# A four-layer graph network on one core: GpSimd's sums one group further ahead, and group 0 of the attention normed by ACT's root and VectorE

### What does this kernel compute?

```python
x = layernorm(x + L0(x, adj))   # two graph convolutions, then LSTMs over windows of 1, 2, 3 and 4 nodes
x = layernorm(x + L1(x, adj))   # A_hat @ x, W1, batch norm, relu, W2, batch norm
x = layernorm(x + L2(x, adj))   # edge attention: Q and V products, scores, softmax over edges, W_out
x = layernorm(x + L3(x, adj))   # three adj * adj convolutions
# layernorm: (x - mean) / sqrt(var + 1e-5)
```

### What does the change do?

In `l1_first` GpSimd makes the sum of group g + 3 after the power of group g, and the sums ahead of the loop are moved accordingly; VectorE's add of group 1 moves to an earlier cell of the LSTM. In the attention's start group 0 gets its root from ACT (Sqrt) and VectorE (reciprocal) and its norm from VectorE; ACT norms groups 1 and 3 in place of 0, 2 and 4; ACT's norm, and VectorE's small product before it (`below`), stand a slot later or further down in the slot; GpSimd's power of a group there no longer waits for the same group's added epsilon by a count that includes group 0.

```diff
@@ front, gpsimd
                         l1.total(pool, 4)
+                        l1.total(pool, 5)
                     if (c.p, c.i, c.s, c.q) == (*END, SKIPS - 1, 1):
                         l1.roots(pool, 3)
-                        l1.total(pool, 5)
+                        l1.total(pool, 6)
...
                     l1.roots(pool, g)
-                    if g + 2 < NG:
-                        l1.total(pool, g + 2)
+                    if g + 3 < NG:
+                        l1.total(pool, g + 3)
@@ front, vector
                             l1.add(v, 0)
+                        if here == (1, 0):
+                            l1.add(v, 1)
...
-                        if g:
+                        if g > 1:
                             l1.add(v, g)
@@ l2_l3
-        ON_ACT = (0, 2, 4)
+        ON_ACT = (1, 3)
@@ l2_l3, gpsimd, normalise(g)
-                    root_rows(nc, pool, mv, power, g, gathered, guarded, ready)
+                    if g == 0:
+                        return
+                    root_rows(nc, pool, mv, power, g, gathered, guarded, ready, behind=1)
                     if g in ON_ACT:
                         return
@@ l2_l3, scalar, slot(i): z, then
-                    if i - 2 in ON_ACT:
-                        g = i - 2
-                        act.wait_ge(lowered_a, ON_ACT.index(g) + 1)
-                        for b, x in enumerate(group4(X[:, g, :])):
...
+                    if i == 1:
+
+                        act.wait_ge(made, 2)
+                        act.wait_ge(gathered, 1)
+                        nc.scalar.activation(mv[:, 0:GB, 1], mv[:, 0:GB, 1], ACT.Sqrt, bias=guard[:, 0:1]).then_inc(rooted0, 1)
                     if live(i, 6):
...
                         take_hi(nc, xt[:, u, HI, :], ps[:, 0, :]).then_inc(thi, 1)
+                    if i - 2 in ON_ACT:
+                        g = i - 2
+                        act.wait_ge(lowered_a, on_act(g) + 1)
+                        for b, x in enumerate(group4(X[:, g, :])):
...
@@ l2_l3, vector, slot(i): add of group i - 1, then
+                    if i == 2:
+
+                        v.wait_ge(rooted0, 1)
+                        nc.vector.reciprocal(mv[:, 0:GB, 1], mv[:, 0:GB, 1]).then_inc(inverse0, 1)
+                        v.wait_ge(inverse0, 1)
+                        for b, x in enumerate(group4(X[:, 0, :])):
+                            last = nc.vector.tensor_scalar(x, x, mv[:, b, 0:1], mv[:, b, 1:2], ALU.subtract, ALU.mult)
+                        last.then_inc(normed_v, 1)
                     if live(i, 3):
                         v.wait_ge(thi, i - 2)
                         take_lo(nc, xt[:, u, LO, :], ps[:, 0, :], xt[:, u, HI, :]).then_inc(tlo, 1)
+                    if i - 2 in ON_ACT:
+                        c = slice((i - 2) * GB, (i - 1) * GB)
+                        v.wait_ge(ready, i - 2)
+                        nc.vector.scalar_tensor_tensor(out=below[:, c], in0=mv[:, c, 0], scalar=-1.0, in1=mv[:, c, 1],
+                                                       op0=ALU.mult, op1=ALU.mult).then_inc(lowered_a, 1)
...
-                    if i - 1 in ON_ACT:
-                        c = slice((i - 1) * GB, i * GB)
-                        v.wait_ge(ready, i)
...
```

More of the change, by code:

```diff
@@ L869, in gather_rows, with root_rows @@
     last.then_inc(gathered, 1)
-def root_rows(nc, pool, mv, power, g, gathered, guarded, ready):
+def root_rows(nc, pool, mv, power, g, gathered, guarded, ready, behind=0):
     pool.wait_ge(gathered, g + 1)
@@ L876, in root_rows @@
     nc.gpsimd.tensor_scalar(var, var, EPS_NORM, None, ALU.add).then_inc(guarded, 1)
-    pool.wait_ge(guarded, g + 1)
+    pool.wait_ge(guarded, g + 1 - behind)
     nc.gpsimd.tensor_tensor(var, var, power[:, :], ALU.pow).then_inc(ready, 1)
@@ L1136, in l2_l3 @@
         power = sb("d_power", [128, GB])
+        guard = sb("d_guard", [128, 1])
         X = m.X[:, :, :].rearrange("p (g b) d -> p g (b d)", b=GB)
@@ L1143, in l2_l3 @@
         SUM_BANK, OUT_BANK = 6, 5
+        rooted0, inverse0, normed_v = [sem(f"d_{n}") for n in ("rooted0", "inverse0", "normed_v")]
         made, scaled, back, added, counted, gathered, guarded, ready, centred, normed, lowered_a, normed_a = [
@@ L1160, in l2_l3, with on_act, on_pool @@
         SLOTS = L3 + NG + L3_DEPTH
-        ON_ACT = (0, 2, 4)
+        ON_ACT = (1, 3)
+        def on_act(g):
+            return len([n for n in ON_ACT if n < g])
+        def on_pool(g):
+            return g - 1 - on_act(g)
         with nc.Block() as block:
@@ L1176, in normalise @@
                     nc.gpsimd.tensor_tensor(x2, x2, mean, ALU.subtract).then_inc(centred, 1)
-                    pool.wait_ge(centred, g + 1 - len([n for n in ON_ACT if n < g]))
-                    pool.wait_ge(ready, g + 1)
+                    pool.wait_ge(centred, on_pool(g + 1))
+                    pool.wait_ge(ready, g)
                     nc.gpsimd.tensor_tensor(x2, x2, rstd, ALU.mult).then_inc(normed, 1)
+                nc.gpsimd.memset(guard[:, :], EPS_NORM).then_inc(made, 1)
                 nc.gpsimd.memset(power[:, :], -0.5).then_inc(made, 1)
-                pool.wait_ge(made, 1)
+                pool.wait_ge(made, 2)
                 for i in range(SLOTS):
@@ L1216, in slot @@
                     if live(i, 3):
-                        on_act = len([n for n in ON_ACT if n <= i - 3])
-                        wait(pe, normed, i - 2 - on_act)
-                        wait(pe, normed_a, on_act)
+                        pe.wait_ge(normed_v, 1)
+                        wait(pe, normed, on_pool(i - 2))
+                        wait(pe, normed_a, on_act(i - 2))
                         wait(pe, tlo, i - 3)
@@ L1301, in slot @@
                                              scale=m.bn2[:, 0:1]).then_inc(scaled, 1)
-                    if i - 2 in ON_ACT:
-                        g = i - 2
-                        act.wait_ge(lowered_a, ON_ACT.index(g) + 1)
-                        for b, x in enumerate(group4(X[:, g, :])):
-                            n = g * GB + b
-                            last = nc.scalar.activation(x, x, ACT.Identity, bias=below[:, n:n + 1], scale=mv[:, n, 1:2])
-                        last.then_inc(normed_a, 1)
+                    if i == 1:
+                        act.wait_ge(made, 2)
+                        act.wait_ge(gathered, 1)
+                        nc.scalar.activation(mv[:, 0:GB, 1], mv[:, 0:GB, 1], ACT.Sqrt, bias=guard[:, 0:1]).then_inc(rooted0, 1)
                     if live(i, 6):
@@ L1316, in slot @@
                         take_hi(nc, xt[:, u, HI, :], ps[:, 0, :]).then_inc(thi, 1)
+                    if i - 2 in ON_ACT:
+                        g = i - 2
+                        act.wait_ge(lowered_a, on_act(g) + 1)
+                        for b, x in enumerate(group4(X[:, g, :])):
+                            n = g * GB + b
+                            last = nc.scalar.activation(x, x, ACT.Identity, bias=below[:, n:n + 1], scale=mv[:, n, 1:2])
+                        last.then_inc(normed_a, 1)
                     if live(i, 4):
@@ L1410, in slot @@
                         take_lo(nc, q[:, parity, LO, :, :], qvp[:, :, Q_, :], q[:, parity, HI, :, :]).then_inc(qvlo, 1)
-                    if i - 1 in ON_ACT:
-                        c = slice((i - 1) * GB, i * GB)
-                        v.wait_ge(ready, i)
-                        nc.vector.scalar_tensor_tensor(out=below[:, c], in0=mv[:, c, 0], scalar=-1.0, in1=mv[:, c, 1],
-                                                       op0=ALU.mult, op1=ALU.mult).then_inc(lowered_a, 1)
                     for k in range(2):
```

### What did one profiled run look like?

One profiled execution on the slowest core, in us unless ns is written; L12 is line 12 of the kernel. 1 busy time (PEld: TensorE's weight loads), 2 busy tenths in 40 slices (PEclk: granted clock), 3 DMA queues, 4 the chain that ended last, 5 costly groups with the idle time before them and its releaser, 6 DMA issues. The chain is left out here.

```text
span 809.3 us, 12360 instructions
## 1 busy us (share of the span) xinstructions
PE 749.6 (93%) x4589; PEld 638.1 (79%) x4589; DVE 533.3 (66%) x1380; ACT 465.1 (57%) x822; POOL 210.6 (26%) x263
## 2 busy tenths in 40 slices
PE   6999999999999999897956898999899999999995
PEld 5899978889998877563425776888799999999894
DVE  2899766767777798997665787798324343434444
ACT  1666677667676658776845776255553434344431
POOL 2344422121110142861004675133100101010101
PEclk9999999999999999998987999999899999999998
DMA  5221080000000000000000000000000000000001
GB/s 162 71 77 58 14 236 2 0 1 1 1 1 1 1 0 2 1 0 1 0 0 1 1 2 1 1 2 0 2 1 14 14 27 14 27 14 27 14 26 41
DMA packets 16780, 17.40 MB, mean 22 GB/s; under 512 B 1616, under 2 KB 11472, under 8 KB 16720
## 3 DMA queue, kind: packets, MB, share of 16 engines
q1 hardware_dynamic: 16720, 16.61, 7.0%
HBM read 12.41 MB, written 4.19 MB: 21 GB/s over the span
## 5 line engine op out<-in xcount | busy, mean ns | idle before, releaser
L755 ACT ACTIVATE gates<-ps,lbias 128x512 f32<-128x512 f32 (+1 forms) x252 | 147.9, 636 | 15.7 <-PE ps L112 12.1
L368 POOL TENSOR_TENSOR H<-hf,H 128x512 fp32r<-128x512 f32 (+1 forms) x36 | 50.0, 1390 | 185.1 <-DVE H L537 185.0
L110 PE MATMUL ps<-H,lstm 128*128 128x512 f32 (+1 forms) x252 | 94.3, 374 | 2.2 <-DVE X L980 1.8
L1557 ACT ACTIVATE f_h<-ps 128x512 f32<-128x512 f32 x96 | 57.4, 598 | 64.9 <-PE ps L112 62.0
L112 PE MATMUL ps<-H,lstm 128*128 128x512 f32 (+1 forms) x252 | 92.7, 368 | 0.0
L111 PE MATMUL ps<-H,lstm 128*128 128x512 f32 (+1 forms) x252 | 92.6, 368 | 0.0
L746 ACT ACTIVATE tanc<-cell 128x512 f32<-128x512 f32 (+1 forms) x72 | 41.9, 582 | 67.6 <-DVE cell L598 56.4
L131 DVE TENSOR_TENSOR f_a<-ps,f_a 128x512 fp32r<-128x512 f32 x32 | 22.1, 692 | 86.7 <-ACT f_a L124 86.7
L531 DVE TENSOR_TENSOR hf<-gates,tanc 128x512 f32<-128x512 f32 (+1 forms) x72 | 47.7, 663 | 38.5 <-ACT tanc L746 28.5
L1520 PE MATMUL ps<-whole,f_h 128*128 128x128 f32 x512 | 59.9, 275 | 0.7 <-ACT f_h L1557 0.7
L1520 PEld LDWEIGHTS ps<-whole,f_h 128*128 128x128 f32 x512 | 58.5, 192 | 1.1 <-ACT f_h L1557 1.1
(11 more groups left out here) (226 smaller groups left out, 1876.1 us busy)
## 6 DMA issues: line engine op xcount, KB each, us to landing
fc<-in_xt SPq DMA_DIRECT2D x16, 256.0 KB, 2.7
out<-f_res SPq DMA_DIRECT2D x32, 128.0 KB, 1.9
lraw<-in_lstm_w SPq DMA_DIRECT2D x8, 256.0 KB, 3.0
late_raw<-in_late_w SPq DMA_DIRECT2D x8, 96.0 KB, 3.1
whole<-in_whole_w SPq DMA_DIRECT2D x1, 576.0 KB, 3.9
gnn<-in_gnn_w SPq DMA_DIRECT2D x1, 192.0 KB, 2.4
row_i<-in_src SPq DMA_DIRECT2D x1, 128.0 KB, 3.5
bg0b<-in_bg SPq DMA_DIRECT2D x1, 64.0 KB, 3.2
```

The costliest lines, as they stand in the source:

```text
L110: nc.tensor.matmul(out, wh, xh, start=start, stop=False)
L368: nc.gpsimd.tensor_tensor(lo_, cols(c, hf[:, c.q, 0:c.n]), f32(hi_), ALU.subtract).then_inc(H_done, 1)
L755: nc.scalar.activation(gates[:, c.q, g, 0:c.n], ps[:, 4 * c.q + g, 0:c.n], ACT.Tanh if g == 2 else ACT.Sigmoid, bias=m.lbias[:, col:col + ...
L1557: nc.scalar.activation(BUF[s][:, k, :], ps[:, BANK[s][k], :], ACT.Relu).then_inc(hi[s], 1)
```

### How long did it take before?

| | |
|---|---|
| time, median of 3 runs (lowest to highest) | 809.42 us (807.18 to 811.12) |
| profiled execution: time, span | 811.01 us, 809.3 us |
| busy: PE, DVE, ACT, POOL | 749.6, 533.3, 465.1, 210.6 us |
| stretch 332 to 357 us (first stage of L1): PE, DVE, ACT, POOL busy | 25.00, 24.52, 24.14, 20.31 us of 25.00 |
| stretch 417 to 448 us (start of the attention): PE, DVE, ACT, POOL busy | 18.86, 17.04, 17.35, 10.54 us of 31.00, granted clock 0.72 |
| stretch 448 to 485 us (attention, settled): PE, DVE, ACT, POOL busy | 34.04, 29.68, 26.32, 27.13 us of 37.00, granted clock 1.00 |

### What did the forecast say?

It took the attention's start to be bound by a relay of VectorE, GpSimd, ACT and TensorE. 2.6, 1.7 and 1.1 us gave 5.4 there; with the first normalisation about 5.6, so 803.8 us, range 801.0 to 808.0.

### What happened to the run time?

Run time went down by 0.88%.

The changed kernel takes 801.78 us (median of 5 runs, 800.9 to 802.83) against 809.42 us before (5 runs, 806.92 to 811.12): ratio 0.9912, interval 0.9890 to 0.9933, 7.6 us faster. The profiled execution took 800.9 us, its span is 799.2 us.

What follows compares the result with a forecast made beforehand.

Steps and rivals of the forecast that it cites:

- Group 4 off ACT: Attention's start: with group 4's norm on GpSimd, its slot falls from 7.16 us to the settled loop's 4.53, gaining 2.6 us.
- Groups 0 and 2 off ACT: Attention's start: copies begin about when the product ends, 1.7 us; group 0's root on ACT, norm on VectorE, 1.1 us earlier.
- way to the other side: Attention's start: ACT waits for group 3's root, VectorE's add is held, TensorE stays at half clock; 5.4 us eaten, 810.5 us.
- the forecast's 5.4 us: Attention's start: 2.6 us from group 4, 1.7 from group 2 and 1.1 from group 0, all on the chain.
- The first normalisation: GpSimd's last sum no longer beside a VectorE norm: 1.85 us becomes 1.10, of which 0.2 to 0.7 us counts.
- TensorE's 3.38 us wait: First normalisation: GpSimd's earlier sum removes this TensorE idle time, but VectorE has no gaps from there on, so nothing is counted.

### Why was the prediction right in its sum, in part by luck, and wrong in two steps?

The forecast was 803.8 us, a gain of 5.6 us; measured were 801.78 us and 7.6 us. The main cause of the gain is the attention's start: with that part alone the kernel took 804.58 us, 4.4 us less than the kernel before in the same series (808.96 us). In the traces, the time from the first z (the batch norm that opens the attention) to q's low part of the third group (the last copy of that group's Q and V product) falls from 30.07 to 26.31 us, 3.8 us.

The traces put 6.0 us of work on the change. The forecast came near that partly by luck: its term for groups 0 and 2 was 1.6 us too large, and 1.3 us that it left out, in the LSTM, nearly made up for it.

**Group 4 off ACT, forecast 2.6 us: right.** In program order ACT stood before its copies, waited 1.98 us for a root and normed for 1.65 us. The step from the second group's q low part to the third's was 7.08 us where the settled loop takes 4.53 (the forecast's 7.16 us mixed two views). After the change it is 4.52. With nothing but group 4's norm moved from ACT to GpSimd the time from the first z to the third group's q low part fell by 2.5 us, and the kernel took 805.63 us beside 808.96.

**Groups 0 and 2 off ACT, forecast 1.7 + 1.1 us: mis-sized.** The forecast was that the copies behind the first Q and V product would begin 2.8 us earlier. Counted from the first z they begin 0.6 us earlier (432.80 - 417.96 = 14.84 us before, 428.73 - 414.45 = 14.28 us after), and at the second group's q low part 1.2 us are left (22.99 to 21.79 us). Three things are in this:

- Group 2 came off ACT as forecast: before, the copies began 1.45 us after the product ended, now right at its end.
- Group 0's norm did end 1.5 us earlier after the first z (423.74 + 1.65 - 417.96 = 7.4 us before, 419.24 + 1.11 - 414.45 = 5.9 us after), but the product started only 0.4 us earlier (11.7 to 11.3 us). It stands in TensorE's order behind the transpose of the second group, and that one waited 1.69 us for the second group's norm, now on ACT, which ended 10.5 us after the first z (423.30 + 1.65 - 414.45), where before it ended on GpSimd after 11.2 us (429.20 - 417.96).
- The product itself ran at half clock: 2.9 us, from 425.79 to 428.69, with matmuls of 0.41 us, where before it took 1.7 us at full clock, with matmuls of 0.28 us. The prediction named half clock only as a way to the other side and put nothing for it into its sum.

With matmuls that nobody reads ahead of it in the changed kernel, the granted clock there was 1.00 instead of 0.53, and the second group's q low part came 3.3 us earlier than before (19.69 us), the third group's 5.6 us earlier (24.43 us). So without its half clock the changed kernel would have had the forecast's 5.4 us, and a little more, over this trace of before. The Trainium skill, TensorE: Matmul & The Clock Gate, section on the HAM clock gate, states that the slow clock is the default and activity lifts it; by that rule, the traces agree, at 0.53 without and 1.00 with the extra matmuls.

**The first normalisation, forecast 0.2 to 0.7 us with 0.2 in the sum: right, at the upper end.** VectorE's norm beside a GpSimd sum takes 1.85 us, alone 1.11 us; one of them came free, and the stage went from 89.64 to 88.98 us. That TensorE's 3.38 us wait was worth nothing there held in the trace: with the sums alone made one group ahead, the wait went and the stage still took 89.00 us, the kernel 808.89 us against 808.97. The Trainium skill, SBUF — State Buffer, section on the two separate sides, states that GpSimd and a VectorE operation in a mode with two ports (`tensor_scalar` can be in one) share a pair of ports by an exclusive lock, and that the one that starts second waits until the other has finished. The trace agrees: the norm is four operations, and GpSimd's sum had started first. The first of the four took 1.08 us and ended 0.08 us after the sum; the second took 0.33 us, like each of the two behind it.

```profile
361.27 1.26 POOL L1028 TENSOR_TENSOR c_hsum<-H 128x512 f32<-128x512 f32 x1
361.54 1.08 DVE L1008 TENSOR_SCALAR X<-X,c_mv 128x128 f32<-128x128 f32 x1
362.54 0.33 DVE L1008 TENSOR_SCALAR X<-X,c_mv 128x128 f32<-128x128 f32 x1
```

**Left out: VectorE's add of group 1, 1.3 us.** The prediction puts nothing for this part of the change. TensorE stood 1.75 us in the LSTM's last turn, where it is the engine that is nearly always busy (23.93 of the 26.00 us from 284 to 310), until that add came out of VectorE's queue:

```profile
297.57 0.46 PE L110 MATMUL ps<-H,lstm 128*128 128x512 f32 x1 [1.75 <-DVE X L980]
```

With the add alone moved, the stretch from GpSimd's first sum to the end of the LSTM fell from 47.17 to 45.86 us, as in the changed kernel. The cost stood on the page before, as "2.2 <-DVE X L980 1.8" in the row of the LSTM's matmuls.

**The way to the other side** (group 3's norm on ACT waits as long, half clock through the start, 5.4 us eaten and 1 us lost) came true by half. Half clock held, and it took 1.9 us. ACT did wait, 1.70 us for group 3's root, and then normed it ahead of its copies: the step from the first group's q low part to the second's is 5.50 us, 1.0 us over the settled 4.52. That this is ACT and not the clock shows in two traces with the same 5.50 us, one with the second product partly at half clock, one (the changed kernel with the last layer's start filled) with it at full clock. Against the trace of before it cost nothing, as there the step was 5.75 us, with the second product at half clock; where that product ran at full clock, in the trace with the sums alone changed, it was 4.52 us.

The stages give 6.0 us and the medians 7.6. The rest is not shown piece by piece; what the traces show is half-clock stretches that did not fall alike in all executions. The kernel before had waits behind which the clock can fall: in the trace with the attention's part alone, which still has them, the stretch with the 1.8 us wait was 1.6 us longer than in before and the one with the 3.4 us wait 1.1 us; the change leaves waits of 1.0 and 1.3 us there, behind which the clock stayed in every trace. A third place, the start of the last layer, cost 1.3 to 2.7 us where half clock came: in the kernel before and in four of the variants, one of them the whole change with extra matmuls ahead, and not in the others. With TensorE's idle time filled there in both kernels they took 807.31 and 801.87 us, 5.4 us apart. So the change's own work is 5.4 to 6.0 us. The remaining 1.6 to 2.2 us are within what the kernel before varies by itself: its medians were 809.42, 808.96, 808.97 and 807.33 us in four series. How they divide between removed waits and chance was not settled.

### What carries over to other kernels?

Look at the waits of the engine that bounds a stage, however small, in the row of its costliest operation, and match each part of a change to one of them: here the earlier add, a few lines that the prediction passed over, was worth 1.3 us in the traces, and the sums one group further ahead 0.7 us. In a pipeline's start, an operation that waits in an engine's program order holds back everything behind it: put the relay's short steps first and the waiting one last or on another engine. Before you count a norm that ends earlier, look at what else stands ahead of the operation it feeds: here the next group's transpose did, and 1.5 us became 0.4 us. Size what comes early by the clock that it will find there. Where medians of one kernel differ by 2 us between series, compare stages by the starts of matching rows.

### What did the runs show of the hardware?

A wait of 1.8 us in the middle of dense matmuls was enough, in one of the traces that have it, for TensorE to fall to half clock right behind it (128x512 matmuls 0.63 instead of 0.39 us); in others of the same wait the clock stayed, as in the kernel before. That is an added cost of up to 1.6 us that comes and goes. The Trainium skill, TensorE: Matmul & The Clock Gate, section on the HAM clock gate, states of a kernel's start that the number of slow matmuls varies from run to run. The traces show the like in the middle of a kernel: at the start of the last layer, behind the same idle 2.2 us, the granted clock fell in five traces and stayed at 1.00 in three.

A VectorE operation on 128x128 that alone takes 0.34 us took 1.08 us when GpSimd's sum had started 0.27 us before it, and ended 0.08 us after that sum; the next three took 0.33 us each.

Ahead of the attention, 3.6 us of matmuls in TensorE's idle time and ten small ones later kept the clock at 1.00 from 415 to 429 us. It then fell elsewhere: in that trace to 0.63 from 437 to 441 us, in the next groups, and again in the last layer.
